# Two graph layers: node tiles finished inside the edge loop, a smaller first stage, and one general path

### Which function is being tuned?

```python
# one layer l, cut to its core
w  = act(edge_attr @ Wfc1) @ Wfc2                 # 192 weights per edge; silu in layer 0, relu in layer 1
f0, f1 = x0 @ Wl1_0 * a, einsum(x1, Wl1_1) * a    # the table that the edges gather from
sc     = x0 @ Wsc0 * a,  einsum(x1, Wsc1) * a     # the self-connection
e0, e1 = f0[src], f1[src]                         # gather by source node
m0 = w0 * e0 * sh0                                # four products per edge
m1 = w3 * sum_m(e1 * sh1) / sqrt(3)
m2 = w1 * e0 * sh1
m3 = w2 * e1 * sh0
s  = segment_sum(m, dst)                          # layer 0 divides by the count of edges
conv = s @ Wl2                                    # layer 0 also: times alpha = scal @ Wa
x  = layernorm(x + sc + conv)                     # per node, over 160 features
```

### What was edited?

- The first stage makes the table of layer 0 alone. The tiles are taken in quads of four, loaded into three slots; VectorE scales one pair of tiles and ScalarE the other, and one store writes the quad. The residual of layer 0 is not written to memory any more: each tile's x and transposed x are loaded again when the tile is finished, and TensorE makes the self-connection then.
- Each layer's loop now has steps of one chunk, unrolled by eight, and a tile is started every eight steps: tile n from step 8(n+3) on, at fixed offsets per engine. ScalarE copies its sums out of `acc` once 8n+23 chunks are added. The last two tiles stand at steps of their own (398 and 403).
- There are 403 chunks and 49 tiles, where there were 404 and 52. The input of `hidden` has one bank of PSUM instead of two, and the second serves the tiles.
- `acc` is cleared by ScalarE tile by tile, where GpSimd did it.
- Weights are loaded by the queues of ScalarE and GpSimd, and the index preparation on VectorE stands between the table pairs.
- The general path, which now also runs if a chunk behind a tile's point still reaches into the tile, stands once, behind both layers, and computes both anew.

```diff
-SLOTS = 4
+SLOTS = 1
+RING = 4
+QUAD_SLOTS = 3
+BODY = 8
+HEAD = 5 * BODY
+BEHIND = 3
...
+    base = [BODY * (n + BEHIND) for n in range(NT - 2)]
+    base += [max(base[-1] + 6, C - 5), max(base[-1] + 11, C)]
+    LOAD, STAGE, CONV, GATE, MIX, ROOT, RECIP, NORM = 4, 4, 5, 5, 6, 7, 7, 8
+    TRANS, COPY, MAPS, OUT, RESID, CLEAR = 9, 10, 11, 12, 12, 13
+    STORE = (17, 13)
...
+            for s in range(head):
+                step(s, s % BODY, at_step(s))
+            if n_bodies:
+                with eng.Fori(0, n_bodies) as i:
+                    for k in range(BODY):
+                        def tile(off, k=k):
+                            if (k - off) % BODY:
+                                return None
+                            return i + ((head + k - off) // BODY - BEHIND)
+                        step(i * BODY + (head + k), k, tile)
...
# GpSimd
-                for s in range(2):
-                    pool.wait_ge(tab_stored[s], pairs_before(tile_no(l + 1, 0), 0))
-                if l == 0:
-                    pool.wait_ge(res_ready, n_ntiles)
-                over_chunks(pool, lambda c, k: gather(l, c, k), 0)
+            for k in range(RING):
+                pool.wait_ge(table0_stored[k], 16 * len(range(k, n_quads, RING)))
+            over_steps(pool, lambda c, k, tile: gather(0, c, k), C - 1)
+            pool.wait_ge(tab_stored[0], 16 * (NT - 1))
+            pool.wait_ge(tab_stored[1], 16)
+            over_steps(pool, lambda c, k, tile: gather(1, c, k), C - 1)
...
# ScalarE
+            def stage(l, n):
+                b, number = buf(n), tile_no(l, n)
+                act.wait_ge(acc_added, l * C + (added_before(n) if isinstance(n, int) else n * BODY + ADDED))
...
+                take_sums(n, b).then_inc(sums_staged, 1)
...
+                def step(c, k, tile):
+                    if in_range(c, C):
+                        hidden_act(l, c, k)
+                    if l == 0 and tile(COPY) is not None:
+                        copy_xt(tile(COPY))
+                    if l == 0 and tile(OUT) is not None:
+                        maps_out(tile(OUT))
+                    if tile(STAGE) is not None:
+                        stage(l, tile(STAGE))
+                    if tile(ROOT) is not None:
+                        deviation(l, tile(ROOT))
+                    if l == 0 and tile(CLEAR) is not None:
+                        clear(tile(CLEAR))
...
# VectorE
+            def add_base(n, b):
+                return nc.vector.scalar_tensor_tensor(
+                    out=base_row[:, b, :], in0=node_ps[b][:, SC_AT:SC_AT + FEAT], scalar=node_a[:, bass.ds(held(dve, n), 1)],
+                    in1=x_in[:, b, :], op0=ALU.mult, op1=ALU.add)
...
+                def step(c, k, tile):
+                    if l == 0 and tile(RESID) is not None:
+                        resid(tile(RESID))
+                    if tile(NORM) is not None:
+                        norm(l, tile(NORM))
+                    if tile(MIX) is not None:
+                        mix_in(l, tile(MIX))
+                    if in_range(c - 3, C):
+                        add_sums(l, c - 3, k - 3)
+                    if tile(MIX) is not None:
+                        stats_in(l, tile(MIX))
+                    if tile(GATE) is not None:
+                        gate_first(l, tile(GATE))
+                    if in_range(c, C):
+                        windows(l, c, k)
+                    if tile(MIX) is not None:
+                        aggregate(l, tile(MIX))
+                    if l == 0 and tile(GATE) is not None:
+                        gate_second(tile(GATE))
+                    if in_range(c, C):
+                        products(l, c, k, 0)
+                    if l == 0 and tile(GATE) is not None:
+                        gate_third(tile(GATE))
+                    if in_range(c, C):
+                        products(l, c, k, 1)
+                    if l == 0 and tile(GATE) is not None:
+                        gate_last(tile(GATE))
+                    if tile(RECIP) is not None:
+                        invert_std(l, tile(RECIP))
...
# TensorE
+            def self_mm(b):
+                ps, w = node_ps[b][:, SC_AT:SC_AT + FEAT], nodew[0]
+                mm(ps[:, 0:MUL0], x_in_t[:, b, 0, :], w[:, 1, 0:MUL0], start=True, stop=True, skip_group_check=True)
+                return mm(ps[:, MUL0:FEAT], x_in_t[:, b, 1, :], w[:, 1, MUL0:FEAT], start=True, stop=True,
+                          skip_group_check=True)
...
+                def step(c, k, tile):
+                    if in_range(c, C):
                         fc1(l, c, k)
+                    if in_range(c - 1, C):
+                        fc2(l, c - 1, k - 1)
+                    if l == 0 and tile(TRANS) is not None:
+                        transpose(tile(TRANS))
+                    if l == 0 and tile(MAPS) is not None:
+                        node_maps(tile(MAPS))
+                    if tile(CONV) is not None:
+                        conv(l, tile(CONV))
+                    if in_range(c - 2, C):
+                        sum_edges(l, c - 2, k - 2)
...
```

More of the change, by code:

```diff
@@ L113, in build @@
[L113 to L119 removed]
+        quad_prod = prod[:, :, :, :].rearrange("p k t n -> p (k t n)").rearrange("p (k s e) -> p k s e", k=2, s=2)
+        quad_t = [quad_prod[:, 0, :, :], quad_prod[:, 1, :, :], hidden[:, :, :]]
@@ new lines, in build @@
+        x_in_t = sb("x_in_t", [P, 2, 2, P])
+        x_in = sb("x_in", [P, 2, FEAT])
+        sums = sb("sums", [P, 2, BLOCKS, P])
+        base_row = sb("base_row", [P, 2, FEAT])
+        mixed = sb("mixed", [P, 2, FEAT])
+        x_row = sb("x_row", [P, 2, FEAT])
+        x_t = sb("x_t", [P, 2, 2, P])
+        maps = sb("maps", [P, 2, 2, FEAT])
+        res_out = sb("res_out", [P, 2, FEAT])
+        count1, per_count, scaled, gate, std, rstd = (sb(f"small{i}", [P, 2]) for i in range(6))
+        bn = sb("bn", [P, 2, 6])
@@ new lines, in build @@
+        stats_done, std_done = sem("stats_done"), sem("std_done")
+        rstd_made, normed = sem("rstd_made"), sem("normed")
+        transposed, xt_copied, node_mm = sem("transposed"), sem("xt_copied"), sem("node_mm")
+        maps_ready, res_ready = sem("maps_ready"), sem("res_ready")
+        tab_stored = [sem(f"tab_stored{b}") for b in range(2)]
+        res_stored = [sem(f"res_stored{b}") for b in range(2)]
+        out_stored = [sem(f"out_stored{b}") for b in range(2)]
+        finished = sem("finished")
@@ L215, in over_tiles, with ring, half @@
[L215 to L225, removed]
+            return l * C + c
+        def ring(l, k):
+            return (l * C + k) % RING
+        def half(l, k):
+            return (l * C + k) % 2
@@ new lines, in slot_loads, with tile_no, buf, tiles_before @@
+        def slot_loads(g, slot, each=16):
+            return (each // RING) * (g - slot) + each
+        def tile_no(l, n):
+            return l * NT + n
+        def buf(n):
+            return 1 if isinstance(n, int) and n == NT - 2 else 0
+        def tiles_before(n):
+            return {NT - 2: 0, NT - 1: NT - 2}.get(n, n) if isinstance(n, int) else n
+        def last_user(l, n):
+            if isinstance(n, int) and n >= NT - 2:
+                return l * NT + NT - 2 if n == NT - 1 else max(0, l * NT - 1)
+            return tile_no(l, n)
@@ new lines, in node_loads, with held, over_steps, at_step @@
+        def node_loads(l, n):
+            per_set = 1 if buf(n) else NT - 1
+            return 32 * (tiles_before(n) + 1) if l == 0 else 32 * per_set + 16 * (tiles_before(n) + 1)
+        def held(eng, value):
+            return value if isinstance(value, int) else eng.snap(value)
+        def over_steps(eng, step, last):
+            def at_step(s):
+                def tile(off):
+                    for n in range(NT):
+                        if base[n] + off == s:
+                            return n
+                    return None
+                return tile
+            for s in range(head):
[5 more added lines that the diff above has]
+                            if (k - off) % BODY:
+                                return None
+                            return i + ((head + k - off) // BODY - BEHIND)
+                        step(i * BODY + (head + k), k, tile)
+            for s in range(head + BODY * n_bodies, last + 1):
+                step(s, s % BODY, at_step(s))
@@ L227, in over_windows, with over_general @@
+        def over_general(eng, l, step):
+            with eng.Fori(0, C) as c:
+                step(c, chunk_no(l, c))
         def over_windows(eng, g, step):
@@ L231, in over_windows, with over_tiles, nodew_loads, fc_loads @@
                 step(v, first + v)
[L233 to L243, removed]
-            return out
-        def weight_loads(l):
-            w = {k: d[f"L{l}_{k}"] for k in ("fc1", "fc2", "a", "b", "c", "dd")}
+        def over_tiles(eng, l, step):
+            with eng.Fori(0, NT) as n:
+                step(n, tile_no(l, n))
```

(170 more changed lines are left out.)

980 lines of the change are left out of this document (523 added, 457 removed).

### What did one profiled run look like?

The page is one execution under the profiler, slowest core; times in us unless marked ns, Lnnn a source line. Parts: engine busy times, 40 slices in busy tenths (PEclk is TensorE's granted clock), DMA queues, the critical chain, the costliest instruction groups (busy, mean ns, idle before and its releaser), DMA issues.

```text
span 4355.4 us, 101906 instructions
## 1 busy us (share of the span) xinstructions
PE 3666.3 (84%) x23978; PEld 2887.2 (66%) x23978; DVE 3478.8 (80%) x12587; ACT 553.1 (13%) x1227; POOL 3131.0 (72%) x3323
## 2 busy tenths in 40 slices
PE   5888888888888888888888888888888888888887
PEld 4666666666666666666776766666666666666667
DVE  3888888888888888888778888888888888888887
ACT  2000000000000000000341111111111111111114
POOL 4777777777777777777447777777777777777771
PEclk7999999999999999999989999999999999999999
DMA  7333333333333333333333333333333333333333
GB/s 189 75 74 74 74 74 75 74 74 74 74 74 74 74 74 74 75 74 74 77 95 72 72 72 72 72 72 72 72 72 72 72 72 72 72 72 72 72 72 94
DMA packets 476118, 335.80 MB, mean 77 GB/s; under 512 B 299595, under 2 KB 417626, under 8 KB 476096
## 3 DMA queue, kind: packets, MB, share of 16 engines
q0 software_dynamic: 156256, 266.34, 26.3%
q1 hardware_dynamic: 319840, 69.22, 7.9%
HBM read 313.90 MB, written 21.30 MB: 77 GB/s over the span
## 4 chain that ended last, share of the span: by engine, by line
POOL 26%; issue 16%; DVE 3%; DMA 3%; PE 3%; DVEq 0%; POOLq 0%; ACT 0%; ACTq 0%; SPq 0%
POOL rows L389 26%; DMA rows<-table,src 3%; PE bank L779 1%; DVE hot L577 1%; PE bank L854 1%; DVE sh_dot L588 1%; PE bank L780 0%; PE bank L851 0%; DVE prod L619 0%; PE bank L852 0%; DVE prod L623 0%; DVE prod L615 0%; DVE x_row L697 0%; DVEq L649 0%; POOLq L191 0%
## 5 line engine op out<-in xcount | busy, mean ns | idle before, releaser
L389 POOL DMA_INDIRECT rows<-table,src x3232 | 3058.4, 946 | 1048.8 <-issue 961.6
L827 PE MATMUL bank<-hot,prod 128*128 128x96 f32 x6464 | 1403.6, 299 | 612.2 <-DVE acc L643 608.8
L827 PEld LDWEIGHTS bank<-hot,prod 128*128 128x128 f32 x6464 | 986.2, 192 | 965.2 <-DVE prod L623 629.7
L829 PE MATMUL bank<-hot,prod 128*128 128x48 f32 x6464 | 1123.8, 256 | 0.0
L829 PEld LDWEIGHTS bank<-hot,prod 128*128 128x128 f32 x6464 | 985.4, 193 | 0.0
L583 DVE TENSOR_TENSOR sh_vec<-rows,sph 128x384 f32<-128x384 f32 x808 | 451.6, 559 | 557.4 <-DMA rows<-table,src 557.3
L451 ACT ACTIVATE hidden<-bank 128x256 f32<-128x256 f32 (+1 forms) x808 | 395.9, 490 | 3628.4 <-PE bank L792 3628.4
L615 DVE TENSOR_TENSOR prod<-bank,rows 128x256 f32<-128x256 f32 x1616 | 677.1, 419 | 114.8 <-PE bank L805 3.5
L792 PE MATMUL bank<-attr,fc1w 128*128 128x256 f32 (+1 forms) x1616 | 740.4, 541 | 8.5 <-DVE convw L558 4.3
L809 PEld LDWEIGHTS bank<-fc2w,hidden 100*128 100x128 f32 x3232 | 566.0, 195 | 213.1 <-issue 211.7
L805 PE MATMUL bank<-fc2w,hidden 128*128 128x384 f32 x1616 | 614.5, 505 | 1.0 <-ACT hidden L451 1.0
(11 more groups left out here) (93 smaller groups left out, 1462.1 us busy)
## 6 DMA issues: line engine op xcount, KB each, us to landing
rows<-table,src POOLq DMA_INDIRECT x3232
attr<-in_attr SPq DMA_DIRECT2D x404, 32.0 KB
src<-in_src SPq DMA_DIRECT2D x808, 2.0 KB
sph<-in_sph SPq DMA_DIRECT2D x808, 8.0 KB
table<-maps SPq DMA_DIRECT2D x52, 160.0 KB, 2.0
resid<-res_out SPq DMA_DIRECT2D x52, 160.0 KB, 2.0
res_in<-resid SPq DMA_DIRECT2D x52, 160.0 KB, 2.3
attr<-in_attr SPq DMA_DIRECT2D x404, 20.0 KB
```

Of the source, the lines that this page charges most:

```text
L389: return nc.gpsimd.indirect_dma_start(out=rows[:, k, t, :], out_offset=None, in_=d[f"table{l}"], in_offset=bass.IndirectOffsetOnAxis(ap=sr ...
L827: mm(ps[:, 0:AB_COLS], p[:, 0:C_AT], h[:, 0:SPH, :].rearrange("p b w -> p (b w)"), start=(t == 0), stop=last, skip_group_check=True)
L829: done = mm(ps[:, AB_COLS:COUNT_COLS], p[:, C_AT:PROD], h[:, 0:SPH + 1:SPH, :], start=False, stop=last, skip_group_check=True)
```

### How long did it take before?

| what | before |
|---|---|
| time, median of 3 runs | 4354.8 us (4354.56 to 4355.71) |
| the profiled execution: its own time, its span | 4357.23 us, 4355.4 us |
| granted TensorE clock, mean | 0.973 |
| PE busy | 3666.3 us (84%) |
| VectorE (DVE) busy | 3478.8 us (80%) |
| GpSimd (POOL) busy | 3131.0 us (72%) |
| ScalarE (ACT) busy | 553.1 us (13%) |
| moved by DMA | 335.80 MB, mean 77 GB/s |

### What happened to the run time?

The kernel now needs 3.8% less time.

| | before | changed |
|---|---|---|
| time, median | 4354.68 us (4354.23 to 4355.71) | 4187.72 us (4185.39 to 4190.84) |
| ratio to before | | 0.9617, 95% interval 0.96 to 0.9633 |
| the profiled execution: its own time, its span | 4357.23 us, 4355.4 us | 4190.84 us, 4189.0 us |

What follows compares the result with a forecast made beforehand. GpSimd's gathers, one every 1.25 us, were taken to bound the edge stages. Head 55, edges twice 2015, middle 28 and end 21 gave 4134 us; plus 12 for held-up gathers, 4146 us, between 4122 and 4195 us.

Steps and rivals of the forecast that it cites:

- node work fits beside the gathers: Edge stages: node tiles bring VectorE to 4.44 and TensorE to 4.63 us per chunk, below 5.0, so the gather pace holds.
- The chain between the layers: Last gather to the next layer's first: chunk's products and sums, one tile's convolution, gate, norm, transpose, maps, store; about 28 us.
- that at the end: Behind the last gather of the second layer: the same chain as between the layers, but shorter, about 21 us.
- The strongest way to the other side: Both layers: VectorE and TensorE wait for each other, 5.6 us per chunk, 4620 us in all; slower given 0.03.
- the term for the head: Before the first gather: transposed input in, one table out, half the bytes or less; with start and latency some 55 us.
- the 12 us for gathers held up by VectorE: Gather stages: each tile's one or two short SCALAR_TENSOR_TENSORs and a normalization hold gathers up, 12 us added in all.
- the two stages of gathers over 2015 us: Edge stages of both layers: one chunk fewer, 403 chunks at 5.0 us, 2015 us each.

### Why was the prediction right in direction and size, and where it missed?

The main cause of the gain: the kernel is paced by GpSimd, one gather every 1.25 us, 1612 per layer, and no stage can be shorter than its gathers. The change puts the node tiles beside them, in the same loop. The time between the layers in which no gather ran fell from 135.9 to 27.0 us, and that behind the last gather from 85.2 to 18.8 us: 175 us together. The first stage gave 14 us more, and the gathers took 22 us back, although each layer has one chunk, 5 us, less. With the tiles of layer 1 alone behind the edges again, the end was 260 us long instead of 19, the gathers of that layer 10 us shorter, and the kernel took 4420 us. For layer 0 the same cause is read from the trace; its tiles were not moved back.

- That node work fits beside the gathers, predicted at 4.44 us of VectorE and 4.63 us of TensorE per chunk, held in layer 0, which has the larger tiles: 4.32 and 4.58 us, under 5.0. A tile added some 1.7 us of VectorE and 2.6 us of TensorE, where 2.6 and 3.0 us had been estimated.
- The chain between the layers, put at 28 us, took 27.0; that at the end, put at 21 us, took 18.8.
- The strongest way to the other side, VectorE and TensorE waiting for each other until a chunk takes 5.6 us, did not come: a chunk took 5.06 and 5.03 us. But the way was open: with each tile's VectorE instructions moved behind the chunk's first ones, TensorE waited 87 us (39 tiles, a window of 1600 us of layer 0) for the row that it transposes, VectorE waited 132 us for TensorE's sums, and the kernel took 4205.55 us, 18 us more.
- **Missed: the first stage, put at 55 us from bytes and start; it took 78.4 us.** The bytes fell about as said, from 19.5 to 10.5 MB, and they were not the limit. The scaling of the table's weights, 0.2 us of VectorE, stood behind GpSimd's memset of `acc` from 11.9 to 32.5 us, and TensorE waited for it. With `acc` zeroed by ScalarE the first gather started at 57.2 us and the kernel took 4162.88 us. Before, the memset stood at 22.8 to 45 us, behind more weight loads, when the scaling had long been done; the change moved the loads to another queue, so the memset came earlier and met it. The step that failed is the term for the head: the prediction costed the bytes of the stage and never asked what would now run side by side.
- **Missed: the 12 us for gathers held up by VectorE. They lost 36.5 us (24.0 and 12.5), against 2.5 us before.** The mechanism was right in kind: a gather that starts while VectorE runs certain instructions takes longer, by about what is left of that instruction. The instructions were the wrong ones. The prediction counted the few of each tile; 32.6 of the 36.5 us lie in gathers that started in two of every chunk that had been there all along, the product of the gathered rows with the edges' values and the spread of the one-hot matrix, each a TENSOR_TENSOR of 0.55 us with both inputs in SBUF. Only 2.6 us lie in gathers that started in a tile's normalization. The node work shifts VectorE's phase: with layer 1's tiles taken out of its loop, the stretch of that layer fell from 12.5 to 2.0 us. And the phase alone is enough: one more TENSOR_REDUCE of 0.68 us per chunk in the kernel before cost 182 us ahead of these two, and 1.4 us, no more than the scatter, at the chunk's end. What sets the phase in layer 0 of the changed kernel, tile by tile, is open: moving the tiles' instructions behind the two took layer 1's stretch to 3.0 us, but layer 0's from 24.0 to 42.5 us.

That the time fell into the range is in part luck: the two misses, 23 us each, went the same way, nothing in the working allowed for the first, and the range's upper end lay 7 us above the measured time.

The sum closes: 4146 us predicted, +23.4 for the first stage, +23.3 and +11.5 for the two stages of gathers over 2015 us, -12 that the prediction had already added for them, -1.0 and -2.2 for the two chains: 4189.0 us, the span.

The Trainium skill, "SBUF — State Buffer", section "Who interferes with whom", says that `cast` and `tensor_scalar` in a 2-port mode and a GpSimd instruction exclude each other for the whole instruction, whoever comes first. This case's trace agrees: 20.69 us for a TENSOR_SCALAR beside GpSimd's one memset, 0.20 us without it. With the memset in 50 pieces a CAST of 24 columns was held over all that were left, 17.26 us, not for one piece alone; without them it took 0.17 us. The same section says that a VectorE instruction with two SBUF inputs contends with a GpSimd instruction that reads SBUF, and that `tensor_reduce` does not on this chip. The trace agrees with both: the gathers, which read their indices from SBUF, lasted 1103 ns in the mean in layer 0 of the changed kernel when they started in such a TENSOR_TENSOR, and the 258 there that started in the chunk's TENSOR_REDUCE lasted 946 ns.

### What carries over to other kernels?

Find the engine that sets the pace and count the time in which it does nothing; work put beside it is cheap as long as the others stay under its pace with their waits: here 175 us of waiting went for 32 us of longer gathers. Before moving an instruction of GpSimd or VectorE, look at what it will then run beside: a long memset on GpSimd can stop a 0.2 us instruction of VectorE for all its length, and everything behind it. Where VectorE has little slack, its phase against GpSimd's instruction starts is a cost of its own, and it is seen in the mean duration of GpSimd's instructions, not in anyone's idle time.

### What did the runs show of the hardware?

- A gather is held only at its start: those that started with 0.3 to 0.5 us of a TENSOR_TENSOR with two SBUF inputs left lasted 0.2 to 0.4 us longer, those with 0.1 to 0.2 us left at most 0.07 us, and those that were under way when one began lasted 945 to 946 ns. A SCALAR_TENSOR_TENSOR with 1.2 us left made one gather 1.09 us longer.
- VectorE's MEMSETs and TENSOR_TENSORs were not held by GpSimd's memset (0.48 us for 512 columns and 0.49 us for a table pair while its pieces ran); its CAST and TENSOR_SCALAR were, and 50 pieces one behind the other held a CAST to the end of the last, 17.26 us.
- The granted TensorE clock in the gather stages went from 0.98 to 0.95 and 0.94 with the node work in them (means near the upper of its two levels, 2.4 GHz), and was 0.99 in layer 1 when its tiles were taken out; TensorE's busy share was 90%, 89% and 84%. No cost to the gathers shows: the pause between two of them stayed at 0.30 us.
- In the table stage of the changed kernel the loads of TensorE's weights last 333 ns in the mean, against 190 to 205 ns for the groups on the page of the whole kernel, although the rows show a granted clock of 1.00. TensorE is busy throughout the 42 us of that stage once the weights are there. What makes the loads longer was not tried, nor whether they set the 42 us.
